# Order of waits in a Householder loop, a spectrum radius moved into it, and flags counted in halves

### What is the reference?

```python
def _L0_gnn_ref(features, A, W1, b1, W2, b2):
    deg = jnp.sum(A, axis=0) + jnp.sum(A, axis=1) - jnp.diagonal(A)
    d_inv_sqrt = jnp.where(deg > 0, jax.lax.rsqrt(deg), 0.0)
    L = jnp.diag(deg) - A
    L_norm = d_inv_sqrt[:, None] * L * d_inv_sqrt[None, :]
    _, U = jnp.linalg.eigh(L_norm)
    agg = jnp.einsum('mn,bnd->bmd', U.T, features)
    h = jax.nn.relu(agg @ W1 + b1)
    out = h @ W2 + b2
    return jnp.einsum('nm,bmd->bnd', U, out)

h = jnp.maximum(_layernorm(x, axis=-1), 0.0)
x = x + _L0_gnn_ref(h, adj, ...)
h = jnp.maximum(_layernorm(x, axis=-1), 0.0)
x = x + _L1_gnn_ref(h, adj, ...)
```

### Which lines change?

Four things. (a) Where several waits stand ahead of one instruction, their order is turned in the Householder loop (GpSimd's and ScalarE's first products, VectorE's `q_col`, `x_col` and `tu`) and in the refinements; TensorE's wait for U_T moves behind two matmuls that do not read it, and one of those writes another PSUM bank. (b) The radius, the shifts and the first diagonal element are computed in steps 3 to 14 of the loop, one instruction of VectorE at the end of a step, and no longer ahead of it. (c) The count of negative pivots takes the flags of the upper half, adds those of the lower half, halves twice more in 16 bits and reduces the 16 x 12 that are left, where it reduced 128 x 12 in 32 bits. (d) In a refinement two VectorE instructions no longer wait at once for the reciprocal.

```diff
             for k in range(STEPS):
                 w, beta, tau = k + 1, betas[:, k:k + 1], taus[:, k:k + 1]
+                gp.wait_ge(beta_ready, k + 1)
                 gp.wait_ge(a_ready, k + 1)
-                gp.wait_ge(beta_ready, k + 1)
                 pool.tensor_scalar(ab, A[:, w:w + 1], beta, None, ALU.mult).then_inc(ab_ready, 1)
...
+                act.wait_ge(col_psum, k + 1)
                 act.wait_ge(inv_below_ready, k + 1)
-                act.wait_ge(col_psum, k + 1)
                 A_.activation(y_scaled, bank[2][:, 0:1], ACT.Identity, bias=ident_tiny[:, w + 1:w + 2], scale=inv_below).then_inc(ysc_ready, 1)
...
-            pe.wait_ge(radius_ready, 1)
-            mm(bank[6][:, 0:N], small[:, 22:23].to_broadcast([N, N]), ident[:, 0:N]).then_inc(radius_row, 1)
-            mm(bank[7][:, 0:1], ident[:, 0:1].to_broadcast([N, N]), lap[:, 0:1]).then_inc(first_diag, 1)
             def setup_tensor(k):
+                if k == RADIUS_AT + 3:
+                    pe.wait_ge(radius_ready, 1)
+                    mm(bank[6][:, 0:N], small[:, 22:23].to_broadcast([N, N]), ident[:, 0:N]).then_inc(radius_row, 1)
+                    mm(bank[7][:, 0:1], ident[:, 0:1].to_broadcast([N, N]), lap[:, 0:1]).then_inc(first_diag, 1)
...
             for r in range(REFINEMENTS):
                 pe.wait_ge(u_ready, r + 1)
-                pe.wait_ge(ut_ready, r + 1)
-                mm(p_row, lap, U[:, :]).then_inc(lu_psum, 1)
+                mm(bank[4][:, 0:N], lap, U[:, :]).then_inc(lu_psum, 1)
                 mm(p_x, U[:, :], U[:, :]).then_inc(gram_psum, 1)
...
                 pe.wait_ge(e_ready, r + 1)
+                pe.wait_ge(ut_ready, r + 1)
                 mm(p_x, U_T[:, :], E).then_inc(correction_psum, 1)
...
-            then(D.tensor_tensor(Z, lap, ident[:, 0:N], ALU.subtract))
-            then(stt(scratch, Z, -1.0, Z, ALU.mult, ALU.max))
-            D.tensor_reduce(c(22), scratch, AX_X, ALU.add).then_inc(radius_ready, 1)
-            dve.wait_ge(radius_row, 1)
-            then(D.tensor_reduce(c(23), bank[6][:, 0:N], AX_X, ALU.max))
...
-            then(D.tensor_scalar(shifts, shift_index[:, :], cell, tmp, ALU.mult, ALU.add))
-            dve.wait_ge(first_diag, 1)
-            then(D.tensor_copy(d_row[:, 0:1], bank[7][:, 0:1]))
...
+            def radius_setup(k):
+                if RADIUS_AT < k <= RADIUS_AT + 11 and k not in (RADIUS_AT + 3, RADIUS_AT + 4, RADIUS_AT + 5):
+                    after(radius_done[0])
+                if k == RADIUS_AT:
+                    radius_done[0] = ops(D.tensor_tensor(Z, lap, ident[:, 0:N], ALU.subtract))
+                if k == RADIUS_AT + 1:
+                    radius_done[0] = ops(stt(Z, Z, -1.0, Z, ALU.mult, ALU.max))
+                if k == RADIUS_AT + 2:
+                    D.tensor_reduce(c(22), Z, AX_X, ALU.add).then_inc(radius_ready, 1)
+                if k == RADIUS_AT + 5:
+                    dve.wait_ge(radius_row, 1)
+                    radius_done[0] = ops(D.tensor_reduce(c(23), bank[6][:, 0:N], AX_X, ALU.max))
...
+                if k == RADIUS_AT + 11:
+                    ops(D.tensor_scalar(shifts, shift_index[:, :], cell, tmp, ALU.mult, ALU.add))
+                    dve.wait_ge(first_diag, 1)
+                    ops(D.tensor_copy(d_row[:, 0:1], bank[7][:, 0:1]))
...
+                dve.wait_ge(tau_ready, k + 1)
                 dve.wait_ge(inv_below_ready, k + 1)
-                dve.wait_ge(tau_ready, k + 1)
                 q_done = ops(stt(q_col, x_col, tau, inv_below, ALU.mult, ALU.mult))
+                dve.wait_ge(ysc_ready, k + 1)
                 after(q_done)
-                dve.wait_ge(ysc_ready, k + 1)
                 stt(x_col, q_col, m_col, y_scaled, ALU.mult, ALU.subtract).then_inc(x_ready, 1)
...
+                after(k_done)
                 dve.wait_ge(xrt_ready, k + 1)
-                after(k_done)
                 tu_done = ops(stt(tu, tx, k_col, pab, ALU.mult, ALU.subtract))
                 after(tu_done)
                 stt(A[:, w + 1:N], x_row_tau[:, w + 1:N], tu, B[:, w + 1:N], ALU.mult, ALU.subtract).then_inc(a_ready, 1)
+                radius_setup(k)
...
-                negative = flags if last else pivots
-                go(D.tensor_scalar(negative, pivots, 0.0, None, ALU.is_lt))
-                go(D.tensor_reduce(counts, negative.rearrange("p (k s) -> p s k", s=SHIFTS), AX_X, ALU.add))
+                go(D.tensor_scalar(flags[:, 0:HALF * SHIFTS], pivots[:, HALF * SHIFTS:], 0.0, None, ALU.is_lt))
+                go(stt(pair_sums, pivots[:, 0:HALF * SHIFTS], 0.0, flags[:, 0:HALF * SHIFTS], ALU.is_lt, ALU.add))
+                go(D.tensor_tensor(four_sums, pair_sums[:, 0:HALF // 2 * SHIFTS], pair_sums[:, HALF // 2 * SHIFTS:], ALU.add))
+                go(D.tensor_tensor(eight_sums, four_sums[:, 0:HALF // 4 * SHIFTS], four_sums[:, HALF // 4 * SHIFTS:], ALU.add))
+                go(D.tensor_reduce(counts, eight_sums.rearrange("p (k s) -> p s k", s=SHIFTS), AX_X, ALU.add))
...
-                D.tensor_copy(LU, p_row).then_inc(lu_ready, 1)
+                D.tensor_copy(LU, bank[4][:, 0:N]).then_inc(lu_ready, 1)
                 dve.wait_ge(gram_psum, r + 1)
                 then(diagonal(c(0), p_x))
-                then(D.reciprocal(c(2), c(0)))
+                norms_done = ops(D.reciprocal(c(2), c(0)))
                 dve.wait_ge(rayleigh_psum, r + 1)
+                after(norms_done)
                 then(diagonal(c(1), p_prod))
```

More of the change, by code:

```diff
@@ L44 @@
 W_SUMS, W_SUMS_AT, SETUP_AT, W_MAX_AT, BLOCKS_AT = 12, 2, 17, 30, 40
+RADIUS_AT = 3
 SHIFTS = 12
@@ L205, in build_program @@
         rest2, flips = E, LU
-        flags = pack_tile[:, 0:N * SHIFTS]
+        flags = pack_tile[:, 0:HALF * SHIFTS // 2].bitcast(F16)
+        pair_sums = pack_tile[:, HALF * SHIFTS // 2:HALF * SHIFTS].bitcast(F16)
+        four_sums = pack_tile[:, HALF * SHIFTS:HALF * SHIFTS * 5 // 4].bitcast(F16)
+        eight_sums = pack_tile[:, HALF * SHIFTS * 5 // 4:HALF * SHIFTS * 11 // 8].bitcast(F16)
         levels = [level_masks[:, i * N:(i + 1) * N] for i in range(LEVELS)]
@@ L989, in after @@
                 dve.wait_ge(dve_step, n)
+            def radius_setup(k):
[10 more added lines that the diff above has]
+                    radius_done[0] = ops(D.tensor_reduce(c(23), bank[6][:, 0:N], AX_X, ALU.max))
+                if k == RADIUS_AT + 6:
+                    radius_done[0] = ops(D.tensor_scalar(c(24), c(23), 1.0001, 1e-3, ALU.mult, ALU.add))
+                if k == RADIUS_AT + 7:
+                    radius_done[0] = ops(D.tensor_scalar(low, c(24), -1.0, 1.0, ALU.mult, ALU.add))
+                if k == RADIUS_AT + 8:
+                    radius_done[0] = ops(D.tensor_scalar(cell, c(24), 2.0 / (N * SHIFTS), None, ALU.mult))
+                if k == RADIUS_AT + 9:
+                    radius_done[0] = ops(D.tensor_scalar(width, cell, float(SHIFTS), None, ALU.mult))
+                if k == RADIUS_AT + 10:
+                    radius_done[0] = ops(D.tensor_scalar(tmp, row_index, width, low, ALU.mult, ALU.add))
+                if k == RADIUS_AT + 11:
+                    ops(D.tensor_scalar(shifts, shift_index[:, :], cell, tmp, ALU.mult, ALU.add))
+                    dve.wait_ge(first_diag, 1)
+                    ops(D.tensor_copy(d_row[:, 0:1], bank[7][:, 0:1]))
+            radius_done = [0]
             def setup_dve(k):
```

### What did one profiled run look like?

How to read it: one execution, slowest core, us unless ns; L and a number is a source line. 1 busy time by engine, 2 the same in 40 slices (tenths; PEclk the granted TensorE clock), 3 DMA queues, 4 the chain that set the end, 5 groups by cost and what they waited for, 6 DMA issues and landing times.

```text
span 1312.6 us, 20910 instructions
## 1 busy us (share of the span) xinstructions
PE 1121.7 (85%) x5316; PEld 743.2 (57%) x5316; DVE 1062.9 (81%) x4134; ACT 827.0 (63%) x1924; POOL 111.8 (9%) x346
## 2 busy tenths in 40 slices
PE   6889998888765664379999999999999999899997
PEld 4677777777634554268878874433334444545444
DVE  6988888888999999758875648887777777678887
ACT  4555555444365665012277678877779999987883
POOL 4222222222300000022100000000000000000000
PEclk9999999999976667579999999999999999899998
DMA  8300000000000000000000000000000000002113
GB/s 239 93 1 1 1 1 1 1 1 1 1 1 0 0 0 0 0 1 0 0 1 0 0 0 0 0 0 0 0 0 1 0 0 0 1 1 65 45 35 113
DMA packets 23036, 19.93 MB, mean 15 GB/s; under 512 B 788, under 2 KB 17848, under 8 KB 22968
## 3 DMA queue, kind: packets, MB, share of 16 engines
q1 hardware_dynamic: 22968, 19.22, 5.2%
HBM read 10.83 MB, written 8.39 MB: 15 GB/s over the span
## 4 chain that ended last, share of the span: by engine, by line
PE 41%; DVE 36%; ACT 14%; issue 6%; DVEq 1%; ACTq 0%; POOL 0%; POOLq 0%
PE bank L646 41%; DVE work L925 14%; ACT work L610 7%; DVE step_cols L925 4%; ACT step_cols L481 3%; ACT work L618 2%; DVE work L1125 2%; DVE work L1127 2%; DVE work L1387 1%; DVE H L1406 1%; DVE work L1393 1%; DVE work L1391 1%; DVE H L925 1%; DVE work L1143 1%; DVE work L1186 1%
## 5 line engine op out<-in xcount | busy, mean ns | idle before, releaser
L646 PE MATMUL bank<-work 128*128 128x1 f32 (+46 forms) x1050 | 291.1, 409 | 47.9 <-DVE work L925 30.9
L646 PEld LDWEIGHTS bank<-work 128*128 128x128 f32 x1050 | 241.6, 319 | 99.3 <-DVE work L925 94.3
L925 DVE SCALAR_TENSOR_TENSOR work<-work 128x12 f32<-128x12 f32 (+5 forms) x726 | 229.9, 346 | 79.9 <-ACT work L618 75.4
L610 ACT ACTIVATE work<-bank,bias_cols,sign_tmp 128x512 f32<-128x512 f32 (+2 forms) x364 | 247.9, 756 | 31.1 <-PE bank L646 30.8
L646 PE MATMUL bank<-work,split_weights 128*128 128x512 f16 (+2 forms) x768 | 172.7, 372 | 4.2 <-DVE work L1406 3.1
L646 PEld LDWEIGHTS bank<-work,split_weights 128*128 128x128 f16 x768 | 72.1, 99 | 93.1 <-DVE work L925 9.2
L618 ACT ACTIVATE work<-work 128x512 f32<-128x512 f32 (+2 forms) x132 | 81.1, 619 | 52.0 <-DVE work L1393 26.4
L646 PE MATMUL bank<-H,split_weights 128*128 x336 | 81.3, 393 | 8.4 <-ACT work L610 6.3
L646 PE MATMUL bank<-normal_turned,split_weights 128*128 128x504 f16 (+1 forms) x396 | 81.7, 360 | 6.4 <-ACT work L610 6.4
L646 PE MATMUL bank<-H,gate_weights 128*128 x192 | 85.1, 598 | 1.3 <-ACT H L574 1.1
L646 PE MATMUL bank<-pack_tile,split_weights 128*128 128x512 f16 x360 | 82.5, 379 | 4.2 <-ACT work L610 4.2
(11 more groups left out here) (317 smaller groups left out, 2102.9 us busy)
## 6 DMA issues: line engine op xcount, KB each, us to landing
out_dram<-X SPq DMA_DIRECT2D x32, 256.0 KB, 2.3
w<-in_L_gnn_W_dram SPq DMA_DIRECT2D x2, 64.0 KB
wg<-in_L_gnn_Wg_dram SPq DMA_DIRECT2D x2, 64.0 KB
X<-in_x_dram SPq DMA_DIRECT2D x8, 0.5 KB, 11.0
adj_s<-in_adj_dram SPq DMA_DIRECT2D x1, 64.0 KB, 1.9
bias_rows<-in_L_gnn_b_dram SPq DMA_DIRECT2D x2, 0.5 KB
bias_rows<-in_L_gnn_bg_dram SPq DMA_DIRECT2D x2, 0.5 KB
bias_rows<-in_L_gnn_bih_dram SPq DMA_DIRECT2D x1, 8.0 KB
```

The source lines that it names most:

```text
L610: A_.activation(unit(gate_slot[a][gi], z), unit(bank[4 * a + gi], z), GATE_FUNC[gi], bias=bias_cols[:, c:c + 1], scale=1.0 if p == 1 else ...
L646: return T.matmul(dst, lhsT, rhs, start=kw.get("start", True), stop=kw.get("stop", True))
L925: return D.scalar_tensor_tensor(dst, in0, scalar, in1, op0, op1)
```

### How fast was the old version?

| | us |
|---|---|
| median of 3 runs | 1314.43 |
| range | 1313.89 to 1314.64 |
| profiled execution, its time | 1314.31 |
| profiled execution, its span | 1312.6 |
| busy in the span: TensorE (PE) | 1121.7 |
| busy: VectorE (DVE) | 1062.9 |
| busy: ScalarE (ACT) | 827.0 |
| busy: GpSimd (POOL) | 111.8 |

### What did the forecast say?

Up to the eigenvectors the engines take turns, with VectorE on nearly every turn, so savings there shorten the run. Radius 2.9 + flags 3.2 + refinements 1.1 + order of waits 5.7 = 12.9 us, giving 1301.5 us, range 1294 to 1308.

### What happened to the run time?

The edit saved 1.3% of the run time.

The changed kernel takes 1297.14 us (1296.92 to 1297.48) against 1314.16 us before: 17.0 us less, a ratio of 0.987 (95% interval 0.9858 to 0.9883). The prediction was 1301.5 us, within 1294 to 1308.

A forecast was written before the change was run, and what follows sets the result against it.

The forecast's parts named there:

- a gap: Householder loop: x starts 0.10 us after ScalarE's column, dependent instructions elsewhere after 0.03; read as a separate second wait, some 0.07 us.
- the largest term: Order of waits at VectorE's update of x in the Householder loop: saves 0.045 us over 126 steps, 5.7 us.
- the radius: Setup ahead of the Householder loop: moving it into VectorE's waits saves 3.9 us, gives back 1.0, net 2.9.
- its own rival: Householder loop: an instruction carries its last wait, adding 17.6 us against 7.2 saved, time 1324.8 us; chance of slower 0.04.
- That early steps lose: Early Householder steps, where q ends last: the turned order at x may lose a little; no separate size given.
- The give-back: Householder loop: 1.0 us returned, by instructions over 128 columns overfilling VectorE's gap and first rows of x asked for earlier.
- VectorE instructions over 128 columns: Radius work in the loop: about 0.29 us each, more than VectorE's wait for the next norm; part of 1.0 us returned.
- The flags: Counts of negative pivots: five new instructions replace flags and strided reduce costing 3.80 us together; three passes save 3.2 us.
- The refinements: TensorE starts each refinement without waiting for the 0.28 us update of U_T; four times, saving 1.1 us.

### Why was the prediction right, and where its terms were off?

The time went from 1314.16 to 1297.14 us. The main cause is the order of waits in the Householder loop. With that order alone put back, and all the rest of the change left in, the kernel took 1309.73 us, so the order is worth 12.6 of the 17.0 us. An instruction holds the wait that the program names first, and each other wait is an instruction ahead of it, from which 0.063 to 0.066 us pass until the real one starts. At three places of the loop the wait that came last was, in most steps, the one named last, so these 0.06 us lay on the path again and again. Late in the loop a step took 2.57 us with the old order and 2.41 with the new one, whatever else was changed.

- *The prediction read this from a gap*: an update of x, the column that the next step begins with, that started 0.10 us after its last input, where a dependent instruction elsewhere followed in 0.03. That reading was right: with the wait held by the update itself, it starts 0.033 us after ScalarE's column in the later steps. The time lay in the forecast range (1301.5 us, 1294 to 1308), but in part by the width of that range: the largest term was under half of what it measured, 5.7 against 12.6 us, and the radius, which gave 1.0 less than forecast, and a stretch behind that lost 1.3 took some of it back.
- *The step that was mis-sized* is the term of the order of waits, by its count of places: it took one turned wait on the path, 0.045 us a step on average, 5.7 us, though its own rival, in which the turned order costs time, counted two turns a step. There are three on one loop, which runs from x over the column tu and A to TensorE's product, ScalarE's column and back to x: with 25 columns left the turn fell from 2.58 to 2.41 us. Put back alone, the order at x cost 2.9 us (half of the 5.7 taken for it), that at ScalarE's column 4.5 and that at tu 1.55; the two remaining pairs, at q and at GpSimd's first product, cost 2.4 together. Only the gap at x had been looked for; ScalarE's wait for TensorE and VectorE's wait for its own k were in the same stretch of the timeline.
- *That early steps lose* was right: with only the order at x put back, the first 32 steps were 1.2 us shorter than in the changed kernel, 0.3 of it by a shorter wait for a load and 0.9 since q ends last there.
- *The prices of single places do not quite add up*, which the prediction, with one place, had no need to ask: 2.9 + 4.5 + 1.55 + 2.4 = 11.35 us by single places, 12.6 for all at once. The shortfall is largely in the middle of the loop, where the way over A and the one through q are nearly equally long (in steps 40 to 55 the medians give 0.05 us by single places, 0.08 together).
- *The radius was taken for 2.9 us net*, 3.9 saved ahead of the loop and 1.0 given back. The loop begins 3.7 us earlier, but with the radius alone ahead of it again the kernel took 1299.04 us: it is worth 1.9. The give-back, forecast at 1.0, is 1.8 us in the loop. The wait for the first rows of x was foreseen and made its step 0.47 us longer (the same step took 2.81 to 3.33 us in the traces with the radius in the loop, 2.77 with it ahead); the step with the two matmuls is 0.26 longer. The net rest of 1.1 was not foreseen: eight single steps are 0.14 to 0.33 us longer each, nearly all by pauses of VectorE for which the trace shows no wait, and others are a little shorter. What the prediction named in its place, VectorE instructions over 128 columns that do not fit into its idle time, does not show: the four steps that hold these (3, 4, 5 and 8) are no longer than with the radius ahead.
- *The flags were taken for 3.2 us* in three counts. The five instructions take 2.64 us where two took 3.80, so 3 x 1.16 = 3.5, less 0.1 for each count in hand-overs; from the start of the flags to the instruction behind the reduce the first count went from 3.83 to 2.80 us. The stretch of counts and factorisation fell by 3.4; this is read from the traces, the old count was not put back by itself.
- On the 16-bit additions of the new count the Trainium skill, "VectorE: DVE Perf Modes", section "Mode 2×_1P — pack two bf16 into one 32-bit read", states two results a cycle where all is 16 bits wide and dense. The trace agrees: from 192 to 384 elements the 16-bit addition grew by 0.10 us (257 to 357 ns), 0.52 ns an element, where a 32-bit one grew from 0.95 us (768 elements) to 1.76 (1536), 1.05 ns an element.
- *The refinements were taken for 1.1 us*: TensorE no longer waits for the update of U_T, and VectorE's idle time ahead of the copy of TensorE's first product (LU) fell by 4 x 0.26 us, as forecast. VectorE's wait for the product formed from LU fell too, from 0.37 to 0.26 us each; its pair of waits is turned as well. Together 1.5 for the stretch, read from one trace each; in the other traces with the same code there it took 50.3 to 51.2 us, so 0.5 of this is open, and neither part was put back by itself.
- *Not foreseen*: 1.3 us are given back in the stream of matmuls behind the eigenvectors, in which nothing was changed. In the traces all of it arises between about 868 and 1000 us of the kernel before, in one loop of an LSTM stage, whose first round is 0.37 us longer and each later one 0.10 to 0.15. Other variants with the same instructions in that part took 735.3 to 736.5 us for it, against 734.8 before; what sets this was not tried and stays open.

The strongest rival in the prediction, that an instruction carries its last wait and the turned order adds 17.6 us, fell: the instruction carries the first.

### What carries over to other kernels?

Where several waits stand ahead of one instruction, find in the trace which is fulfilled last and let the instruction itself hold it; in this kernel that is the one named first, and each misplaced wait on the loop that binds cost 0.03 to 0.06 us a step, late in the loop. Follow the whole loop from one start of an instruction to its next and look at every engine's pair of waits on it, since two loops of like length hide the price of a single place. Work moved from ahead of a loop into its idle time does not come free: here half of what it saved came back in the loop, by an earlier meeting with a load, by two matmuls in one step, and by pauses of VectorE in single steps whose cause stays open.

### What did the runs show of the hardware that was not expected?

- A wait that is an instruction of its own takes 0.063 us on ScalarE and 0.066 us on VectorE from the start of its record, when its wait is over, to the start of the instruction behind it; this lies on the path only when it is fulfilled last. From the end of ScalarE's column to the start of the update of x there passed 0.102 us with the separate wait and 0.033 us with the wait held by the instruction itself (medians of later steps).
- VectorE's reduce to 12 sums of 128 values each in 32 bits, read with a stride of 12 elements, took 2.84 us for 1536 elements, 1.85 ns an element; another of the same size, to 128 sums of 12 values read with a stride of 128, took 2.72 us. One to 64 sums of 12 values, 768 elements read densely, took 0.95 us, 1.24 ns an element; none of 1536 elements read densely stands in these traces.
- In the Householder loop VectorE paused for 0.26 to 0.35 us ahead of one instruction in single steps, although what that instruction waited for was there, and in other steps when part of its program stood elsewhere. A packet of a DMA queue of the kind "instruction" started in each of these steps; what sets the pauses was not tried.
